# Audio tower on one core: nine warming matmuls in place of six, and a one-row product moved behind a projection

## The diff under test

On TensorE `keep_warm` runs nine matmuls in place of six, and `spread_constants` goes from ahead of `project_first(0)` to behind it. On ScalarE `out_constants`, which waits for that product, goes from ahead of the second pair's first tap to behind the squares of batch 0.

```diff
             pe.wait_ge(warm_ready, 2)
-            keep_warm(6)
+            keep_warm(9)
+            project_first(0)
             spread_constants()
-            project_first(0)
             bias_row()
             project_first(1)
             qk_product()
...
                 nc.scalar.activation(lin_blk[half, b * D:(b + 1) * D], lin_t[half, :], ACT.Identity,
                                      bias=neg_mean[half, 1:2]).then_inc(lin_ready, 1)
-            out_constants()
             first_tap(1)
             squares(0)
+            out_constants()
             out_cb()
             first_tap(2)
             squares(1)
```

## The computation

```python
x_sp = depthwise_conv3(x, conv_w) + conv_b
x_mixed = einsum('btc,dc->btd', swap(x_sp), lin_w) + lin_b + emb.mean(axis=0)
h = layernorm(x_mixed) * ln_g + ln_b

n = layernorm(h)
QK = (n @ K[0]) @ (n @ K[1]).T
c0 = argmin(sum(QK, axis=2)[0])
A = where(row == c0, 0, softmax(QK / 8))
h = h + A @ (n @ K[2])

n = layernorm(h)
h = h + gelu(n @ tril(W1).T + b1) @ tril(W2).T + b2
```

## Baseline

| | before |
|---|---|
| median of 3 runs | 98.48 us |
| the three runs | 94.77, 98.69, 98.48 us |
| the profiled execution's own time | 94.77 us |
| its span | 93.0 us |
| busy: PE, PEld, DVE, ACT, POOL | 87.3, 74.2, 73.4, 70.6, 49.1 us |
| chain that ended last, by engine | PE 81%, ACT 4%, DVE 3%, POOL 3%, DMA 3% |
| PE busy in 5:7, 7:9, 9:11, 11:13 us | 2.00, 2.00, 1.46, 1.83 us |
| granted clock (PEclk), every stretch | 1.00 |

### Its profile

How to read it: one execution, slowest core, us unless ns; L and a number is a source line. 1 busy time by engine, 2 the same in 40 slices (tenths; PEclk the granted TensorE clock), 3 DMA queues, 4 the chain that set the end, 5 groups by cost and what they waited for, 6 DMA issues and landing times.

```text
span 93.0 us, 2024 instructions
## 1 busy us (share of the span) xinstructions
PE 87.3 (94%) x568; PEld 74.2 (80%) x568; DVE 73.4 (79%) x291; ACT 70.6 (76%) x220; POOL 49.1 (53%) x77
## 2 busy tenths in 40 slices
PE   4999799999999999999999999999999999999940
PEld 1356657889999999989999999989997879696920
DVE  4338899995999999599997989789987294988540
ACT  2798679997999999879896938987659965726310
POOL 7007998667435573729529996625007506309600
PEclk9999999999999999999999999999999999999999
DMA  1991000000000000000000000000000003067263
GB/s 15 277 298 50 0 0 0 7 0 0 0 7 0 0 0 0 11 0 0 4 0 0 4 0 0 7 0 0 0 0 0 7 0 110 0 179 218 86 190 110
DMA packets 3845, 3.67 MB, mean 39 GB/s; under 512 B 425, under 2 KB 3834, under 8 KB 3834
## 3 DMA queue, kind: packets, MB, share of 16 engines
q1 hardware_dynamic: 3482, 3.23, 12.3%
q10 hardware_dynamic: 352, 0.30, 1.1%
HBM read 1.49 MB, written 2.05 MB: 38 GB/s over the span
## 4 chain that ended last, share of the span: by engine, by line
PE 81%; ACT 4%; DVE 3%; POOL 3%; DMA 3%; issue 1%; DVEq 0%; POOLq 0%
PE bank_o L522 15%; PE bank_s L497 15%; PE bank_at L509 8%; PE bank_pv L473 8%; PE bank_pv L482 7%; PE bank_s L558 7%; PE bank_nt L548 4%; PE bank_x L395 4%; PE bank_x L536 4%; PE bank_nt L462 4%; DMA tok_w<-tok_dram 3%; PE bank_pv L548 3%; POOL root_head L238 2%; PE bank_o L395 1%; PE bank_x L388 1%
## 5 line engine op out<-in xcount | busy, mean ns | idle before, releaser
L522 PE MATMUL bank_o<-pv,at_sb 125*125 125x129 f32 x128 | 16.8, 273 | 0.0
L522 PEld LDWEIGHTS bank_o<-pv,at_sb 125*125 125x125 f32 x128 | 15.7, 187 | 0.6 <-issue 0.5
L497 PE MATMUL bank_s<-n1t,pv 128*125 128x250 f32 x64 | 16.1, 374 | 0.0
L815 ACT ACTIVATE a<-bank_s,neg_max 125x250 f32<-125x250 f32 x32 | 13.3, 476 | 2.3 <-DVE neg_max L1064 2.3
L823 ACT ACTIVATE at_sb<-bank_at 125x500 f32<-125x500 f32 x16 | 9.5, 595 | 3.2 <-PE bank_at L509 2.7
L497 PEld LDWEIGHTS bank_s<-n1t,pv 128*125 128x125 f32 x64 | 10.8, 187 | 0.8
L1064 DVE TENSOR_REDUCE neg_max<-bank_s 125x2 f32<-125x500 f32 x16 | 10.7, 667 | 0.2
L299 POOL TENSOR_TENSOR hb_all<-h_all,rows_sb 125x512 f32<-125x512 f32 (+1 forms) x9 | 10.4, 1170 | 0.8 <-DVE h_all L1075 0.8
L293 POOL TENSOR_TENSOR h_all<-h_all,rows_sb 125x512 f32<-125x512 f32 x6 | 7.6, 1271 | 5.8 <-DVE h_all L1038 5.8
L1075 DVE SCALAR_TENSOR_TENSOR h_all<-bank_o,rinv_keep,h_all 125x128 f32<-125x128 f32 x32 | 9.8, 347 | 0.6
L267 POOL TENSOR_TENSOR ve<-mv,eps 125x8 f32<-125x8 f32 (+2 forms) x6 | 1.6, 259 | 15.7 <-DVE mv L1088 15.7
(11 more groups left out here) (140 smaller groups left out, 194.2 us busy)
## 6 DMA issues: line engine op xcount, KB each, us to landing
out_dram<-hb_all SPq DMA_DIRECT2D x7, 224.0 KB
x_all<-x_dram SPq DMA_DIRECT2D x8, 125.0 KB, 3.2
w_sb<-weights_dram SPq DMA_DIRECT2D x1, 192.0 KB, 3.6
out_dram<-hb_all SPq DMA_DIRECT2D x6, 26.0 KB
tok_w<-tok_dram ACTq DMA_DIRECT2D x1, 130.0 KB, 3.0
w_sb<-weights_dram SPq DMA_DIRECT2D x1, 128.5 KB, 3.4
out_dram<-hb_all ACTq DMA_DIRECT2D x1, 112.0 KB
out_dram<-hb_all SPq DMA_DIRECT2D x1, 112.0 KB
```

Of the source, the lines that this page charges most:

```text
L497: last = nc.tensor.matmul(s_ps[b % 2][:, a, :], p_sb(b)[:, a * H:(a + 1) * H], n1t[b % 2][:, :], start=True, stop=True)
L522: last = nc.tensor.matmul(o_ps[:, a, 0:DV], at_sb[:, c, a * H:(a + 1) * H], v_sb(b, c), start=(c == 0), stop=(c == 1))
L815: last = nc.scalar.activation(a_sb[b % 2][:, a, :], s_ps[b % 2][:, a, :], ACT.Exp, bias=neg_max[b % 2][:, a:a + 1])
```

## A guess before measuring

The prediction took TensorE to bound the steady part (81% of the chain of waits), with the change acting on the first 8 us. Its sum was 98.48 - 3.71 + 0.2 = 95.0 us, between 94.2 and 98.7.

## Measured

| | before | after |
|---|---|---|
| median of 42 runs | 98.21 us | 95.48 us |
| lowest to highest | 94.51 to 99.21 us | 94.69 to 96.99 us |
| runs below 95.2 us | 13, mean 94.75 | 16, mean 94.88 |
| runs from 95.3 to 95.9 us | 0 | 20, mean 95.59 |
| runs from 96.7 to 97.0 us | 0 | 6, mean 96.84 |

The ratio leaves out runs over 1.5% above the shortest of the same kernel: it compares the 13 short runs of before with 36 of after, so that by it the change costs 0.55%, while the median over all 42 runs falls by 98.21 - 95.48 = 2.73 us (2.8%).

The account below looks back on a forecast made before the run.

Parts of the forecast that it names:

- the change acts on the head alone: First 8 us, where TensorE waits for its inputs and must be brought up to speed: the change acts there.
- the 3.71 us between the short and the long runs of before: Head: the difference between 98.48 and 94.77 us was taken for a later rise of TensorE's clock.
- The start of the projection: Head, TensorE: the projection can start within about 0.1 us of its old 5.01 us.
- the 1.37 forecast: Head, TensorE: three added matmuls of 0.46 us, 1.37 us in all, where the one-row product of 1.05 us stood.
- The bias copy 0.5 us later: Head: the copy moves from 7.03 us to 7.8 us, about 0.5 us later, still ahead of the cast at 8.21.
- The charge of 0.2 us at the end: ScalarE's later work slips by up to 0.5 us, of which 0.2 us is charged to the end.
- the term of -3.71 us: Head, TensorE's clock: most executions now get the early rise, which takes 3.71 us off 98.48 us.
- The forecast of faster: Whole kernel: faster by over 2%, given a chance of 0.53.
- The rival: Head: the median execution keeps the late rise and the shift costs 0.2 us: 98.7 us; within 2% had 0.41.

## Afterwards

### Why the prediction was wrong

The main cause of the measured outcome is the moment at which TensorE's clock rises in the head, and whether it then stays. Going by the times, it was early in 13 of 42 runs before (mean 94.75 us); the other 29 took 97.9 us or more. After, no run lies above 97.0, but only 16 of 42 are at the short level (mean 94.88), 20 lie at 95.3 to 95.8 us and six at 96.8 to 97.0. The ratio compares the 13 with 16 + 20: (16 x 94.876 + 20 x 95.587) / 36 = 95.27 us, over 94.75 the measured 1.0055. The 16 short runs alone lie 0.12 us above the 13. Traces show the cause for three short runs and for one of 96.81 us; for the 29 long runs of before and the 20 in the middle, which were not traced, it is inferred.

That a late rise costs as much as the long runs of before lose was shown by leaving three warming matmuls in place of six: in the traced run the rise came at about 14 us and the first scores 3.85 us later, and the four runs took 97.8 to 98.8 us. The Trainium skill's page "TensorE: Matmul & The Clock Gate", section "What's actually happening", says that the throttled clock is the default and activity releases it; the traces agree, 0.43 us for each 512-column warming matmul (1.2 GHz) and then, for the bias matmul of the second pair, 1.02 us where the lower clock takes 1.91.

Point by point:

- That the change acts on the head alone: right. From the first scores on (15.86 us after, 15.87 before) the traces run in step.
- That the 3.71 us between the short and the long runs of before are a late rise: made likely by the kernel with three warming matmuls, which lies at the long level and shows the rise at about 14 us. The long runs of before themselves were not traced.
- The start of the projection, within 0.1 us of 5.01 us: it came at 4.82. The three more matmuls took 3.73 - 2.74 = 0.99 us in place of the 1.37 forecast, as the last of them ran at the upper clock.
- The bias copy 0.5 us later, "at 7.8 us", ahead of the cast at 8.21: 7.03 + 0.5 is 7.5. It came at 7.44 us, and the cast that reads it came earlier too, at 7.84.
- The charge of 0.2 us at the end for a slip of ScalarE's work: mis-sized. A slip came, 0.62 us at TensorE's first query-key product, but it was taken up by the 0.58 us for which TensorE had waited for the bias row ahead of 11 us; nothing of it was left at the first scores (15.86 us, 15.87 before).
- That most executions would now get the early rise of the traced run, the term of -3.71 us: this step failed. The prediction knew two levels, 94.8 and 98.5 us, and moved the median from one to the other. The changed kernel has levels between them: a traced run of 96.81 us rose during the projection and fell back to half speed at 9 us, 2.09 us lost, all of it before the first scores. The median fell by 2.73 us in place of 3.51 (98.48 to 95.0). That 95.0 lies only 0.48 us from the measured 95.48 doesn't bear the step out, and is in part luck: the median run is one of the middle group, which the prediction didn't have.
- The forecast of faster: it took the long runs of before for the kernel's own time. Compared like with like, the short runs of before had the early rise already, and there was nothing to gain on them, only the middle group to lose: 1.0055.
- The rival, that the rise doesn't depend on these matmuls: it fell, as 29 of 42 runs lay above 97.9 us before and none of 42 after.

Which part does what: nine matmuls with the product left ahead of the projection gave eight of 12 runs at 95.0 to 95.9 us and four at 100.2 to 100.4. The order alone, with six, gave one run of six at 94.77 and the others at 97.8 to 99.9; in the traced one TensorE idles for 0.90 us ahead of the projection and the clock falls at about 7.4 us. That the gap causes the fall is likely but wasn't tested by itself. So neither the length of the dense start nor the place of the product decides alone. Both together kept all 42 runs below 97.0 us. With twelve matmuls behind which the projection came next, all ten runs lay at 94.95 to 96.39 us, but the median was 96.07.

Open: the middle group. Of 21 recorded runs at 95.3 to 95.9 us, 12 have a mean granted clock of 0.990 to 0.992 and nine have 1.000. The clock fell in the 12, and the size fits (estimate): 0.009 of a span of 93.9 us is 0.85 us of full clock missing, and these runs lie 0.81 us above the short ones. By the same sum the traced run of 96.81 us misses 2.0 us and was 2.09 us longer; but 0.3 us of what it misses lies behind TensorE's last matmul, and it had also risen late. For the nine, which lie 0.6 us above the short ones, a later first rise is left as the likely cause. None of the 21 was traced. Nor was it separated whether the one-row product itself or the later projection makes the 100 us runs of the nine matmuls alone; these too were not traced.

### What to carry to other kernels

Where the runs of one kernel lie in groups, find out what the groups are before a change is priced: a profile of the shortest run shows a kernel that the median run is not. A median then tells mostly which group holds half of the runs: the kernel before had a median of 98.21 us with 13 short runs in 42, and of 94.93 us in a set of 13 runs on another chip with seven short ones. So warming of TensorE has to be judged over many executions and by shares; here nine matmuls behind which the projection stood ready moved the median by 2.73 us while the traced run didn't change. A gap between the warming and the first real work is probably worth closing: the traced run with six warming matmuls and 0.90 us of idle time behind them lost 3.03 us, though one run of that kernel in six was short. Too long a warming costs the wait of the real work behind it: with twelve the projection started at 6.29 us in place of 4.82, and the span of the traced run was 1.6 us longer.

### What the hardware showed that was not expected

- The granted clock in the records says nothing of the time ahead of the first rise. With three warming matmuls the window of 7.4 to 14.3 us below shows it (PE, PEld, DVE, ACT and POOL busy, then the clock): 1.00, where the 512-column matmul took 1.91 us, as it did at a recorded 0.50 in the kernel with six warming matmuls and the product moved. The level ahead of the first rise has to be read from the duration of like matmuls.

```profile
7.40:14.30 6.90, 6.90 (x19) 4.53 (x18) 4.53 (x17) 2.93 (x13) 4.59 (x10) 1.00 0.01 2
```

- The clock can rise and fall again with TensorE shown as busy all the time: 2.00 of 2.00 us in each of the windows from 6 to 12 us of the changed kernel's run of 96.81 us, at 1.00, 0.76 and 0.50.
- The rise moves from run to run of one program: at about 4.5 us in one run of the changed kernel (the ninth matmul took 380 ns), and behind the ninth matmul, after 5 us, in another (all nine took 607 ns or more). The Trainium skill's page "TensorE: Matmul & The Clock Gate", section "What's actually happening", says that the window in which activity is watched "doesn't reset when your kernel starts"; these two traces fit that, and no run here shows the window itself.
